# Scaling gathered messages tile by tile on ACT and DVE instead of batch by batch on POOL

**Trace summary.** One profiled execution on the slowest core, in us unless ns is written; L12 is line 12 of the kernel. 1 busy time (PEld: TensorE's weight loads), 2 busy tenths in 40 slices (PEclk: granted clock), 3 DMA queues, 4 the chain that ended last, 5 costly groups with the idle time before them and its releaser, 6 DMA issues.

```text
span 7654.5 us, 119871 instructions
## 1 busy us (share of the span) xinstructions
PE 4699.6 (61%) x24816; PEld 3222.2 (42%) x24817; DVE 3839.2 (50%) x11769; ACT 2544.2 (33%) x5143; POOL 1771.3 (23%) x1885
## 2 busy tenths in 40 slices
PE   5886675557655556634454333446777776776776
PEld 3453342223333333323332222215667655665664
DVE  3332222545344444457874777764444444555555
ACT  2331231433255555335532555531111111222222
POOL 5423533430222220033302222003221103111100
PEclk9997897777688787867776666677899897877888
DMA  3543552443222222222221323212121112222222
GB/s 116 171 155 106 186 175 94 147 131 115 68 100 93 100 92 89 75 89 93 91 66 54 98 91 98 86 52 77 59 68 62 60 53 85 69 71 76 72 65 77
DMA packets 380393, 712.43 MB, mean 93 GB/s; under 512 B 57386, under 2 KB 63590, under 8 KB 380326
## 3 DMA queue, kind: packets, MB, share of 16 engines
q1 hardware_dynamic: 325670, 594.40, 23.2%
q0 software_dynamic: 54656, 117.32, 5.6%
HBM read 428.85 MB, written 282.64 MB: 93 GB/s over the span
## 4 chain that ended last, share of the span: by engine, by line
PE 37%; DVE 18%; issue 17%; ACT 11%; DVEq 7%; another core or an unknown queue 5%; ACTq 3%; DMA 1%; POOL 0%; SPq 0%; PEldq 0%; POOLq 0%
PE p_edge L1207 7%; DVE stats L1722 5%; PE p_wide L1207 4%; DVEq L393 4%; PE p_agg L1179 4%; ACT v_ring L931 3%; PE p_agg L1181 3%; PE p_agg L1079 3%; PE p_agg L1081 2%; ACT o L931 2%; PE p_wide L1269 2%; PE p_agg L1102 2%; PE p_tr L1233 2%; DVE mv L1726 2%
## 5 line engine op out<-in xcount | busy, mean ns | idle before, releaser
L1179 PE MATMUL p_agg<-onehot,msg 128*128 128x512 f16 (+1 forms) x1490 | 732.4, 492 | 1831.5 <-DVE onehot L1663 1496.5
L1179 PEld LDWEIGHTS p_agg<-onehot,msg 128*128 x1490 | 161.6, 108 | 2189.1 <-issue 2157.0
L736 POOL COPY idx_now<-src_i 128x7 int32 (+1 forms) x140 | 27.4, 195 | 4138.8 <-DVE msg L1653 1296.5
L1663 DVE TENSOR_SCALAR onehot<-iota,dst_f,negbase 128x512 f16<-128x512 f16 (+1 forms) x1490 | 563.8, 413 | 758.9 <-issue 525.9
L1181 PE MATMUL p_agg<-onehot,msg 128*128 128x512 f16 (+1 forms) x1490 | 738.8, 496 | 0.0
L741 POOL DMA_INDIRECT raw<-node_s,idx_now x588 | 580.0, 986 | 230.3 <-issue 169.0
L909 ACT ACTIVATE h_t<-p_tr 128x512 f32<-128x512 f32 x392 | 231.0, 589 | 1056.3 <-PE p_tr L1233 689.1
L1079 PE MATMUL p_agg<-onehot,msg 128*128 128x512 f16 (+1 forms) x894 | 397.9, 445 | 288.9 <-DVE onehot L1500 167.9
L703 POOL DMA_INDIRECT raw<-node_s,src_i x392 | 373.3, 952 | 802.0 <-DMA node_s<-o 381.8
L1500 DVE TENSOR_SCALAR onehot<-iota,dst_f,negbase 128x512 f16<-128x512 f16 (+1 forms) x894 | 342.4, 420 | 379.1 <-PE p_agg L1081 192.8
L741 POOL DMA_INDIRECT raw<-node_x,idx_now x392 | 409.3, 1044 | 149.4 <-issue 107.2
(11 more groups left out here) (249 smaller groups left out, 10098.7 us busy)
## 6 DMA issues: line engine op xcount, KB each, us to landing
res_in<-node_x SPq DMA_DIRECT2D x147, 512.0 KB
h_in<-node_s SPq DMA_DIRECT2D x294, 256.0 KB
feature<-u SPq DMA_DIRECT2D x196, 256.0 KB
node_s<-o SPq DMA_DIRECT2D x196, 256.0 KB
h_in<-feature SPq DMA_DIRECT2D x196, 256.0 KB
h_in<-node_x SPq DMA_DIRECT2D x196, 256.0 KB
node_x<-o SPq DMA_DIRECT2D x98, 512.0 KB
node_s<-o SPq DMA_DIRECT2D x98, 512.0 KB
```

The source lines that it names most:

```text
L1179: nc.tensor.matmul(p_agg[:, a, :], tile_ap(msg, t, 0, D), oh, start=first, stop=True, skip_group_check=True)
L1663: return V.tensor_scalar(tile_ap(onehot, slot), iota[:, :], dst_f[:, bass.ds(t, 1)], negbase[:, bass.ds(it * 2 + a, 1)], ALU.subtract, ALU ...
```

**Starting point.**

| | before |
|---|---|
| time, median of 3 runs | 7650.58 us (7645.01 to 7662.02) |
| profiled execution, its own time | 7656.14 us |
| its span | 7654.5 us |
| PE (TensorE) busy | 4699.6 us, 61% |
| DVE busy | 3839.2 us, 50% |
| ACT busy | 2544.2 us, 33% |
| POOL busy | 1771.3 us, 23% |

**Computes.**

```python
def _sage_conv(x, src, dst, Wl, bl, Wr, n_nodes):
    msg = x[src]
    summed = jax.ops.segment_sum(msg, dst, num_segments=n_nodes)
    cnt = jax.ops.segment_sum(jnp.ones((src.shape[0],), x.dtype), dst, num_segments=n_nodes)
    mean = summed / jnp.maximum(cnt, 1.0)[:, None]
    return mean @ Wl + bl + x @ Wr
...
for Wl, bl, Wr in layers[:-1]:
    h = _sage_conv(h, src, dst, Wl, bl, Wr, n)
    h = jax.nn.relu(h)
return _sage_conv(h, src, dst, Wl, bl, Wr, n)
```

**Patch.** POOL no longer multiplies; it only passes on that a batch has landed. ACT writes the high halves with seven instructions, one for each tile, that scale by a column of `inv_e`; DVE writes the low halves with seven instructions that multiply `raw` by the same column and subtract the high half. `raw` stays unscaled.

```diff
-                    mine = raw[:, slot * BATCH:(slot + 1) * BATCH, :]
-                    share = inv_e[:, e * BATCH:(e + 1) * BATCH].unsqueeze(2).to_broadcast([P, BATCH, D])
-                    nc.gpsimd.tensor_tensor(mine, mine, share, ALU.mult).then_inc(q.batch_in, 1)
+                    pool.sem_inc(q.batch_in, 1)
...
                     wait_apart(act, q.batch_in, e + 1)
-                    nc.scalar.activation(msg[:, bass.ds(e * BATCH, BATCH), 0:D],
-                                         raw[:, bass.ds((e % RING) * BATCH, BATCH), :], ACT.Copy).then_inc(q.hi_done, 1)
+                    for j in range(BATCH):
+                        last = nc.scalar.activation(
+                            tile_ap(msg, e * BATCH + j, 0, D), tile_ap(raw, (e % RING) * BATCH + j), ACT.Copy,
+                            scale=inv_e[:, bass.ds(e * BATCH + j, 1)])
+                    last.then_inc(q.hi_done, 1)
...
                     dve.wait_ge(q.hi_done, e + 1)
-                    V.tensor_tensor(msg[:, bass.ds(e * BATCH, BATCH), D:2 * D],
-                                    raw[:, bass.ds((e % RING) * BATCH, BATCH), :],
-                                    msg[:, bass.ds(e * BATCH, BATCH), 0:D], ALU.subtract).then_inc(q.lo_done, 1)
+                    dve.sem_inc(passed, 1)
+                    for j in range(BATCH):
+                        last = V.scalar_tensor_tensor(
+                            out=tile_ap(msg, e * BATCH + j, D, 2 * D), in0=tile_ap(raw, (e % RING) * BATCH + j),
+                            scalar=inv_e[:, bass.ds(e * BATCH + j, 1)], in1=tile_ap(msg, e * BATCH + j, 0, D),
+                            op0=ALU.mult, op1=ALU.subtract)
+                    last.then_inc(q.lo_done, 1)
```

**Estimate beforehand.** It took the per-batch chain of ACT, DVE and one-hot before TensorE as the bound: 77 us plus 62 us, less 17 us, gives +122 us, with another 30 us for addresses and some hiding; predicted 7800 us, range 7735 to 7880 us.

**After the run.** Run time went up by 2.9%.

| | before | after |
|---|---|---|
| time, median of 8 runs | 7655.1 us (7638.77 to 7667.88) | 7876.82 us (7866.0 to 7884.47) |
| ratio, 95% interval | | 1.029 (1.0278 to 1.0302) |
| profiled execution: its time, its span | 7656.14, 7654.5 us | 7885.69, 7884.0 us |

The account below looks back on a forecast made before the run.

Parts of the forecast that it names:

- ACT, DVE and the one-hot form a chain that TensorE waits for: Mean-aggregation rounds: in most batches TensorE waits for ACT's instruction, DVE's instruction and the one-hot; POOL's multiplication is not in that chain.
- ACT's link grows by 1.2 us: High halves: seven scaled copies take 2.15 us, not one instruction of 0.95 us; on 64 batches 77 us.
- seven of DVE's operations take about 1.96 us: Low halves: scaled from four operations in 1.12 us; 0.74 us over the 1.22 us mean, on 84 batches 62 us.
- The separate 30 us for addresses: Each new instruction computes more addresses than those of the rows (tile, ring slot, scale, both halves), estimated at another 30 us.
- shorter waits for POOL give back up to 17 us: ACT's ten waits for POOL's multiplication, 44 us in all, become shorter and give back at most 17 us.
- some of the longer links may hide where TensorE is behind: In the rounds, some of the rest of the added time may hide where TensorE is behind; no size given.
- a faster end of about 7600 us: Longer links hide behind TensorE's work; 44 us of POOL waits and about 10 us of DVE lengthening go; faster by over 0.2%: 0.05.

**Why the prediction was right, and where it was not.**

The main cause: each batch's messages go from ACT through DVE and its one-hots to TensorE, and TensorE stands waiting for that. Seven small instructions on each engine made the two links longer (in the typical batch 2.15 us in place of 0.95 on ACT, 2.52 in place of 1.09 on DVE). With POOL's multiplication running, unused, in both, the kernel with seven instructions on each engine took 7805.82 us and the one with a single instruction on each 7584.35 us: the 221 us between them are the loss of the change (222 us). In their rounds TensorE stood 188 us longer for one-hots and was busy 62 us longer with the same matmuls, at granted clocks of 0.88, 0.83 and 0.73 in place of 0.95, 0.87 and 0.76.

- That ACT, DVE and the one-hot form a chain that TensorE waits for: held. TensorE's wait for the one-hots grew from 167.9 to 265.6 us in front of the products with the messages, and from 397.4 to 534.7 us in all. Giving DVE's seven about 0.57 us back in each batch, 48 us in all, made the kernel 29 us faster (12 to 46 us by the intervals).
- That ACT's link grows by 1.2 us: held in the typical batch, 2.15 us. The Trainium skill (VectorE: DVE Perf Modes, on the errata of SBUF-source operations) has VectorE and ScalarE pay a fixed cost per instruction, once for a large tile and per tile for small ones. The trace agrees: six more instructions on the same elements took 1.20 us more, 0.20 us each. At 14 of the 84 batches pauses between the seven made it longer, so the mean is 2.52 us. Of the 77 us that the prediction put on this link, 47 came with ACT's seven alone, over a kernel without POOL's multiplication.
- That seven of DVE's operations take about 1.96 us: this term was too small. They took 2.52 us in the median, 1.30 us over the old mean of 1.22 us and not 0.74; on 84 batches that is 110 us and not 62. The four operations from which it was scaled compute fewer addresses: their line has 704 address computations for 784 operations, that of the seven 1764 for 588. The separate 30 us for addresses, a guess that no row gave, caught part of the 48 us. Reading the scale from a fixed column, one address less, brought the pace from 0.36 to 0.28 us. With DVE's seven alone the kernel took 92 us more than without POOL's multiplication.
- That shorter waits for POOL give back up to 17 us: missed. Taking POOL's multiplication out of the kernel before, with nothing in its place, made it 44 us slower (7704.83 against 7660.58 us); POOL's gathers then run without pauses, and the same multiplication done for nothing restored the time (ratio 1.0009). In the changed kernel this idle work makes no difference (1.0299 with it, 1.029 without), so POOL's relief was worth nothing there.
- That some of the longer links may hide where TensorE is behind: this showed in the second round, where ACT's seven alone cost 8 us and DVE's alone 2 us, but both together 52 us. So the terms of the two links don't simply add, and taken together they did not hide, as a faster end of about 7600 us would have wanted.
- Not in the sum: a longer hand-over (DVE starts 0.56 us after ACT's end in place of 0.37, the medians over the batches, about 16 us in 84), and TensorE's clock. The sum with the measured sizes is 77 + 110 + 16 = 203 us, 19 us short of the loss. Two things are of that size, and neither was tried alone. Over the three rounds the same matmuls kept TensorE busy 1369.41 us after and 1345.58 before, at granted clocks of 0.88, 0.82 and 0.72 in place of 0.92, 0.86 and 0.74; and the pauses between ACT's seven add 31 us (84 times 2.52 less 2.15). So how the loss divides is argued, not shown.

The predicted 7800 us fell 77 us short: DVE's link was sized too small, the gain from POOL didn't come, and a hand-over, the clock and pauses were not counted. The chain and its direction were right, but the size was only just covered: the measured 7876.82 us lies 3 us inside the upper end of the range, 7880 us.

**What to carry to other kernels.**

Work on an engine that runs ahead can be free: here, taking POOL's multiplication away gained nothing. Moving it into two engines that hand over to each other in front of the busiest one can cost much, though both are half idle: here 222 us. Read who waits for whom per batch. When one instruction becomes seven, count the addresses that each computes from loop registers, and scale from a row that computes as many.

**What was unexpected of the hardware.**

- DVE's small operations with addresses from loop registers started 0.36 us apart, and 0.28 us with one address less, while one operation is recorded with 352 ns in both kernels: the sequencer's address computations, not the operation, set the pace.
- Taking 142 us of work off POOL made a kernel slower by 0.5% (0.32 to 0.68%), and doing that work for nothing undid it. At the start of a round, with gathers issued back to back, ACT then stood for 18.36 and 9.96 us on releasers that the profile doesn't name; that the gathers delay these is not shown.
- In the changed kernel's second round ACT's seven were often split (12 of the 14 batches that took over 2.3 us lie there); its timeline:

```profile
1045.14 0.98 ACT L773 ACTIVATE msg<-raw,inv_e  x3 [1.76 <-issue]
1046.98 1.27 ACT L773 ACTIVATE msg<-raw,inv_e  x4 [0.85 <-issue]
```

ACT stands 0.85 us between the third and the fourth tile, waiting for nothing that the profile names; in the chain of waits this lies on one address computation of 0.69 us where the median is 0.07. What delays it was not tried.
